# Decoder layer on one core: input and output row buffers from three to two

## The diff under test

Two of three buffers remain for the inputs (`xin`) and for the outputs (`x2`). A load of sequence n now waits for the first sum of n - 2 (before: n - 3), and the third load, n = 2, waits too. The write of `x2` for sequence n waits for the store of n - 2 (before: n - 3). The semaphores are counted by two instead of by three. The order of the instructions on every engine is the same.

```diff
-        xin = [sb(f"xin{i}", [P, C]) for i in range(3)]
+        xin = [sb(f"xin{i}", [P, C]) for i in range(2)]
...
-        x2 = [sb(f"x2_{i}", [P, C]) for i in range(3)]
+        x2 = [sb(f"x2_{i}", [P, C]) for i in range(2)]
...
             def next_x(n):
-                if n >= 3:
-                    e.wait_ge(sem("dve_x1"), n - 2)
-                load_x(n)
+                if n >= 2:
+                    e.wait_ge(sem("dve_x1"), n - 1)
+                    load_x(n)
 
             def load_x(n):
-                e.dma_start(xin[n % 3][:, :], x[n]).then_inc(sem(f"sp_x{n % 3}"), 16)
+                e.dma_start(xin[n % 2][:, :], x[n]).then_inc(sem(f"sp_x{n % 2}"), 16)
...
             def store(n):
                 e.wait_ge(sem("pool_y"), n + 1)
-                e.dma_start(out[n], x2[n % 3][:, :]).then_inc(sem(f"sp_out{n % 3}"), 16)
+                e.dma_start(out[n], x2[n % 2][:, :]).then_inc(sem(f"sp_out{n % 2}"), 16)
...
             def stats_q(n):
-                e.wait_ge(sem(f"sp_x{n % 3}"), 16 * (n // 3 + 1))
-                norm_stats("q", xin[n % 3][:, :])
+                e.wait_ge(sem(f"sp_x{n % 2}"), 16 * (n // 2 + 1))
+                norm_stats("q", xin[n % 2][:, :])
...
             def normalise_o(n):
                 e.wait_ge(sem("dve_rd"), n + 1)
                 e.wait_ge(sem("pe_ot"), n + 1)
-                if n >= 3:
-                    e.wait_ge(sem(f"sp_out{n % 3}"), 16 * (n // 3))
-                e.tensor_tensor(x2[n % 3][:, :].rearrange("p (h j d) -> p h j d", h=NKV, d=D),
+                if n >= 2:
+                    e.wait_ge(sem(f"sp_out{n % 2}"), 16 * (n // 2))
+                e.tensor_tensor(x2[n % 2][:, :].rearrange("p (h j d) -> p h j d", h=NKV, d=D),
```

More of the change, by code:

```diff
@@ L292, in store @@
                 e.wait_ge(sem("pool_y"), n + 1)
-                e.dma_start(out[n], x2[n % 3][:, :]).then_inc(sem(f"sp_out{n % 3}"), 16)
+                e.dma_start(out[n], x2[n % 2][:, :]).then_inc(sem(f"sp_out{n % 2}"), 16)
             def outputs_landed():
-                for i in range(3):
-                    e.wait_ge(sem(f"sp_out{i}"), 16 * len(range(i, NSEQ, 3)))
+                for i in range(2):
+                    e.wait_ge(sem(f"sp_out{i}"), 16 * NSEQ // 2)
             load("masks")
@@ L1389, in stats_f @@
                 e.wait_ge(sem("pool_x2"), n + 1)
-                norm_stats("f", x2[n % 3][:, :])
+                norm_stats("f", x2[n % 2][:, :])
             def stats_g(n):
@@ L1452, in first_sum @@
                     e.wait_ge(sem("pool_x2"), n - 1)
-                e.tensor_tensor(x1[n % 2][:, :], bank_y[:, :], xin[n % 3][:, :], ALU.add).then_inc(sem("dve_x1"), 1)
+                e.tensor_tensor(x1[n % 2][:, :], bank_y[:, :], xin[n % 2][:, :], ALU.add).then_inc(sem("dve_x1"), 1)
             def maxima(n, i):
@@ L2335, in normalise_q @@
                         e.wait_ge(sem(name), n)
-                e.activation(xn, xin[n % 3][:, :], ACT.Identity, bias=shift["q"][:, 1:2],
+                e.activation(xn, xin[n % 2][:, :], ACT.Identity, bias=shift["q"][:, 1:2],
                              scale=rstd["q"][:, 0:1]).then_inc(sem("act_xn"), 1)
@@ L2350, in normalise_f @@
                     e.wait_ge(sem("dve_res"), n - 1)
-                e.activation(a_bf[n % 2][:, :], x2[n % 3][:, :], ACT.Identity, bias=shift["f"][:, 1:2],
+                e.activation(a_bf[n % 2][:, :], x2[n % 2][:, :], ACT.Identity, bias=shift["f"][:, 1:2],
                              scale=rstd["f"][:, 0:1]).then_inc(sem("act_a"), 1)
@@ L2990, in with_bias @@
                     e.wait_ge(sem("sp_rows"), 16 * 4)
-                e.tensor_tensor(xin[n % 3][:, :], xin[n % 3][:, :], row["bo"][:, :], ALU.add).then_inc(sem("pool_xb"), 1)
+                e.tensor_tensor(xin[n % 2][:, :], xin[n % 2][:, :], row["bo"][:, :], ALU.add).then_inc(sem("pool_xb"), 1)
             def gate_parts(n):
@@ L3005, in second_sum @@
                 e.wait_ge(sem("dve_nm"), n + 1)
-                e.tensor_tensor(x2[n % 3][:, :], x2[n % 3][:, :], x1[n % 2][:, :], ALU.add).then_inc(sem("pool_x2"), 1)
+                e.tensor_tensor(x2[n % 2][:, :], x2[n % 2][:, :], x1[n % 2][:, :], ALU.add).then_inc(sem("pool_x2"), 1)
             def gelu_scale(n, i):
@@ L3015, in last_sum @@
                 e.wait_ge(sem("dve_res"), n + 1)
-                e.tensor_tensor(x2[n % 3][:, :], x2[n % 3][:, :], o_bf[:, :], ALU.add).then_inc(sem("pool_y"), 1)
+                e.tensor_tensor(x2[n % 2][:, :], x2[n % 2][:, :], o_bf[:, :], ALU.add).then_inc(sem("pool_y"), 1)
             def w12_scaled(n):
```

## The computation

```python
# x (32, 128, 512), ctx_512 (32, 128, 128)
x = x + _L0_attn_ref(_layernorm(x), ...)                 # recurrence; sum 1
x = x + _L0_xattn_ref(_layernorm(x), ctx_512, ctx_512)   # attention;  sum 2
x = x + _L0_ffn_ref(_layernorm(x), ...)                  # feed-forward; sum 3
# feed-forward:
x = bf16_round(inputs); residual = bf16_round(inputs)
h = mx_layernorm(x, ln_w, ln_b)
h = mx_linear(h, W1, b1); h = mx_gelu(h); h = mx_linear(h, W2, b2)
return bf16_round(residual + h)
```

## Where the time went without the edit

| | |
|---|---|
| median of 3 runs (lowest to highest) | 1337.96 us (1337.89 to 1340.46) |
| the profiled execution: its time, its span | 1337.89 us, 1336.1 us |
| granted TensorE clock, mean | 0.981 of full speed |
| TensorE busy | 1245.8 us, 93% of the span |
| VectorE busy | 1129.2 us, 85% |
| ScalarE busy | 799.7 us, 60% |
| GpSimd busy | 657.0 us, 49% |
| chain that ended last | PE 62%, DVE 14%, issue 8%, ACT 6%, POOL 4%, DMA 4% |

### Its profile

How to read it: one execution, slowest core, us unless ns; L and a number is a source line. 1 busy time by engine, 2 the same in 40 slices (tenths; PEclk the granted TensorE clock), 3 DMA queues, 4 the chain that set the end, 5 groups by cost and what they waited for, 6 DMA issues and landing times.

```text
span 1336.1 us, 34631 instructions
## 1 busy us (share of the span) xinstructions
PE 1245.8 (93%) x13352; PEld 795.8 (60%) x13352; DVE 1129.2 (85%) x1960; ACT 799.7 (60%) x1565; POOL 657.0 (49%) x700
## 2 busy tenths in 40 slices
PE   4788999999999999999999999999999999999864
PEld 4656555666665566666556666665566666556421
DVE  7899888888888888888788888888888889889885
ACT  3344657566666666666667666666766665666541
POOL 6768354555454444545444454444454544444332
PEclk9889999999999999999999999999999999999987
DMA  7664332222232222222222212223221222231222
GB/s 242 166 150 122 83 82 50 58 58 59 64 71 71 71 38 56 61 61 71 71 71 50 55 52 64 68 71 71 56 52 51 66 64 70 52 80 37 63 54 52
DMA packets 137331, 97.09 MB, mean 73 GB/s; under 512 B 108112, under 2 KB 110160, under 8 KB 136400
## 3 DMA queue, kind: packets, MB, share of 16 engines
q1 hardware_dynamic: 137168, 94.87, 28.0%
HBM read 37.16 MB, written 8.39 MB: 34 GB/s over the span
## 4 chain that ended last, share of the span: by engine, by line
PE 62%; DVE 14%; issue 8%; ACT 6%; POOL 4%; DMA 4%; SPq 1%; ACTq 0%; POOLq 0%; DVEq 0%
PE bank_b L549 15%; PE bank_a L549 7%; PE bank_a L539 7%; PE bank_y L603 6%; PE rt L618 5%; PE rt L631 4%; PE rt L568 3%; PE bank_o L637 2%; PE bank_y L667 2%; PE bank_o L595 2%; DVE amax_g L1500 2%; PE bank_a L658 2%; PE bank_b L658 2%; DMA xin<-x 2%; DVE att L1430 1%
## 5 line engine op out<-in xcount | busy, mean ns | idle before, releaser
L3011 POOL TENSOR_TENSOR gmem<-gmem,unit_g 128x1024 bf16<-128x1024 bf16 x64 | 125.9, 1968 | 246.2 <-DVE unit_g L1512 246.2
L1459 DVE TENSOR_REDUCE negm<-rt 128x16 f32<-128x2048 f32 x64 | 146.3, 2285 | 5.7 <-PE rt L618 3.5
L2433 ACT ACTIVATE pT<-rt 128x2048 f32<-128x2048 f32 x64 | 120.0, 1875 | 26.4 <-PE rt L631 20.5
L667 PE MATMUL bank_y<-w2q,gmem 128*128 128x512 bf16 x512 | 121.3, 389 | 8.6 <-DMA gmem<-gmem 8.6
L549 PE MATMUL bank_a<-mix_r,w_Wr 128*128 128x128 f32 x1024 | 124.1, 280 | 0.9 <-POOL mix_r L2970 0.9
L549 PEld LDWEIGHTS bank_a<-mix_r,w_Wr 128*128 128x128 f32 x1024 | 119.4, 195 | 7.8 <-issue 7.7
L549 PE MATMUL bank_b<-mix_g,w_Wg 128*128 128x128 f32 x1024 | 120.4, 276 | 1.1 <-POOL mix_g L2970 1.1
L549 PEld LDWEIGHTS bank_b<-mix_k,w_Wk 128*128 128x128 f32 x1024 | 118.6, 193 | 4.5 <-issue 3.5
L549 PE MATMUL bank_b<-mix_k,w_Wk 128*128 128x128 f32 x1024 | 119.8, 275 | 0.8 <-DMA w_Wk<-Wk 0.8
L603 PE MATMUL bank_y<-w_Wo,yT 128*128 128x512 f32 x256 | 116.3, 597 | 3.9 <-issue 2.4
L549 PEld LDWEIGHTS bank_b<-mix_g,w_Wg 128*128 128x128 f32 x1024 | 116.8, 192 | 4.0 <-issue 3.2
(11 more groups left out here) (186 smaller groups left out, 2808.4 us busy)
## 6 DMA issues: line engine op xcount, KB each, us to landing
qx<-qdense SPq DMA_DIRECT2D x64, 224.0 KB, 3.0
context<-ctx SPq DMA_DIRECT2D x32, 384.0 KB, 3.2
gmem<-w SPq DMA_DIRECT2D x16, 512.0 KB, 4.2
xin<-x SPq DMA_DIRECT2D x32, 256.0 KB, 3.6
out<-x SPq DMA_DIRECT2D x32, 256.0 KB, 3.2
vp<-vz SPq DMA_DIRECT2D x32, 128.0 KB, 3.1
odense<-oT SPq DMA_DIRECT2D x128, 32.0 KB, 1.9
pT<-Wv SPq DMA_DIRECT2D x1, 1024.0 KB, 9.1
```

The costliest lines, as they stand in the source:

```text
L667: done = e.matmul(bank_y[:, :], gqT[:, t, :], w2q[:, t, :], start=(t == 0), stop=(t == FT - 1))
L1459: e.tensor_reduce(negm[:, 0:H].rearrange("p (g a j) -> p g j a", g=4, a=2)[:, :, 2 * i:2 * i + 2, :], rt[:, :].rearrange("p (g j a s) -> p ...
L2433: e.activation(pT[:, :, :].rearrange("p g n -> p (g n)"), rt[:, :], ACT.Exp, scale=float(D) ** -0.5).then_inc(sem(f"act_ex{i}"), 1)
L3011: e.tensor_tensor(blocks(half), blocks(half), per_block(unit[f"g{i}"], 32), ALU.mult).then_inc(sem(f"pool_gsc{i}"), 1)
```

## Expected

TensorE was taken to bound the middle, with VectorE nearly as full. To 1338 us came 7 for the middle, 3 for the head and 1 for the tail: 1349 us, 8 times in 10 between 1340 and 1361; slower 0.89.

## Timing with the edit

The edit cost 1.1% of the run time.

The changed kernel takes 1352.59 us (median of 4 runs, 1351.16 to 1355.15) against 1337.93 us (4 runs): ratio 1.0108, 95% interval 1.0084 to 1.0132, so 1.1% slower, or 14.7 us. The profiled execution has a span of 1347.5 us, 11.4 us above that of before.

What follows compares the result with a forecast made beforehand.

Steps and rivals of the forecast that it cites:

- the main path: Middle: attention output's write waits 0.7 us for the store; GpSimd's second sum, statistics, hidden row, transpose, then TensorE move along.
- The term of the middle: Steady loop: the write's wait for the store leaves some 0.4 us in each of about 18 periods, 7 us.
- 0.3 us of slack: Middle, before TensorE: the estimated part of the write's 0.7 us delay that costs nothing, about 0.3 us per period.
- up to 1.2 with the semaphore: Middle, write of the attention output: its 0.7 us delay behind the store could reach 1.2 us with the semaphore.
- The inputs: Input loads wait for the first sum of two sequences earlier: nothing in the middle, 3 us head, 1 us tail.
- head and tail: Kernel's start and end: later input loads, in the head also holding up weight transposes, cost 3 us and 1 us.
- The period of the middle: Steady loop bounded by TensorE: a period near 39.4 us, in which VectorE is nearly as full.
- The other side: Stores land in 2.0 us, ahead of the write; head delays fall into VectorE's idle time: about 1338 us; within 0.2%: 0.08.

## Review

### Why the prediction was right, and which term was mis-sized

**The main cause.** Sequences pass through a steady loop of 18 periods, the middle. With two output buffers, VectorE's write of the attention output into such a buffer has to wait for a store that was issued only some 2.5 us earlier. That wait is 20.6 us in all in the middle. Where it is long, it delays the hidden row (the quantised input of the feed-forward part), then the row's transpose by DMA, and then TensorE's up-projection; where it is longer than 1.5 us, it also delays the row maxima of the attention scores, for which TensorE waits. Two output buffers alone made the kernel 0.82% slower, and both pairs 1.08%. With both pairs and the store moved one place up in the queue only 0.10% was left (interval -0.05 to 0.25%), and the wait had fallen from 21.9 us to 2.0 us. Unused third buffers, which restored all addresses, changed nothing (1.03% slower).

**The direction and the main path: right.** The prediction was 1349 us, and 1352.59 us were measured. It said that the store, with a median landing of 3.2 us, comes 0.7 us too late for the write, and that second sum, statistics, hidden row, transpose and TensorE follow. Eleven of the 18 waits were 0.63 to 0.77 us, and most of TensorE's new idle time stands in front of the up-projection that reads the transpose (8.8 us in 7 waits, against 1.1 us). Two branches of the path were missing from it: the way by the row maxima, 0.34 to 1.03 us of idle TensorE in the three periods with the longest waits, and the collision with GpSimd that is told below.

**The term of the middle was too small, and made up wrongly.** The prediction took one typical wait in each of 18 periods, subtracted 0.3 us of slack, and came to 18 x 0.4 = 7 us. The middle lost 11.5 us, and in another way:

- The slack is about 1.2 us, not 0.3. After a wait of 0.65 us TensorE took up the transpose 3.10 us after its issue, when 2.57 us would have done, so 0.5 us of slack was still left. The estimate rested on one period in which the transpose had landed late (4.11 us) in the kernel before; the usual landing there is 2.4 to 2.5 us. The eleven short waits therefore cost nothing.
- The landing is not one number. Seven waits were 1.55 to 2.53 us. Six of them came with a late store: four landings can be read, at 4.0 to 4.7 us, and the other two stores were followed by the write 4.4 and 5.1 us after their issue. The seventh came since the queries ahead of the store took 2.43 us to issue instead of 1.2. All of the middle's loss falls in these seven periods, 12.0 us. The spread was there to be read beforehand: in the trace of the kernel before, seven of the twelve stores of the middle whose landing can be read took 3.8 to 5.0 us.
- A long wait cost about all of its length, 1.7 us on average of 1.9, though 1.2 us of slack had been there. (The one that cost only 0.7 us fell where the kernel before had itself idled TensorE 0.59 us for a late transpose.) It pushed the last step of the hidden row on VectorE behind the start of a GpSimd product, and the step took 1.64 us instead of 0.69. That second delay eats what the slack had saved: 7 x 0.95 = 6.6 us. With the product held back until the step was over, in the changed kernel, the loss fell from 1.08% to 0.59% (0.2 to 0.8 points less by the two intervals), with waits for the store of the same length; in the kernel before, the same edit changed nothing (ratio 0.9999).
- The prediction let the delay grow "up to 1.2 with the semaphore". No run shows such a term: where the landing can be read, the write started 0.13 us after it.

The issue of the queries that took 2.43 us, from the timeline of the transfer queue after:

```profile
859.72 2.43 SPq L244 DMA_DIRECT2D qx<-qdense  x2
862.21 0.58 SPq L293 DMA_DIRECT2D out<-x  x1
```

The Trainium skill, page "SBUF — State Buffer", section "Who interferes with whom", states that a VectorE instruction with two SBUF inputs contends with a GpSimd instruction that reads SBUF, and that the order of issue decides which of the two blocks. The trace agrees: the step reads the row and its scales, started 0.20 us behind a product of 1.29 us, and ended 0.55 us after that product's end; in the kernel before, where it starts 1.07 us ahead of the product, it takes 0.69 us. The other order is seen once, in the changed kernel with unused third buffers: the step started 0.15 us ahead and kept its 0.69 us, and the product took 1.68 us instead of 1.27.

**The inputs: near.** The prediction gave them nothing in the middle and 3 + 1 us in head and tail. Two input buffers alone cost 0.17% (0.07 to 0.27%), about 2 us, and in their trace the middle is 0.6 us longer than before. The load of the fourth sequence was indeed held from 102.4 to 109.0 us, with the transposes of the weights behind it, and that of the seventh from 208.4 to 218.9. But at the next first sum (the residual sum after the recurrence, one per sequence) the kernel was only 0.55 us behind, 0.4 of it from before that load. From the first sum of sequence 0 to that of sequence 6, the five traces with two input buffers took 1.4 us more on average than the three with three (231.7 to 233.9 us against 230.8 to 231.8). The head has room that the prediction did not give it.

**Luck.** That the total came within 4 us owes something to it. Head and tail, for which 4 us stood in the sum, cost about 2, and in the profiled execution nothing (1.4 us lost, 1.5 us given back), while the middle cost 11.5 us instead of 7. The period of the middle was put near 39.4 us; it was 38.7 us on average, which enters no term.

**The other side.** The prediction's way to no loss was a store that lands in 2.0 us, ahead of the write. That did not occur at the 18 waits of the middle, as long as the queries' 448 KB were issued just before the store. Once the store was issued first, 2.0 us was the median landing, and the time nearly that of the kernel before.

**Open.** What makes a store land late is not proved. Transfers of the kernel after, 937 to 946 us, with one such store, issued at 940.3 us:

```profile
GB/s 123 259 382 423 287 41 0 0 0 0 0 0 0 0 82 273 273 319 291 218 373 273 328 364 200 82 82 9 9 9 27 27 27 9 0 0 0 0 0 0
q8 instruction: 1, 0.02, 0.9%
out<-x SPq DMA_DIRECT2D x1, 256.0 KB, 4.7
```

Nearly all is moved in the first half, and then a trickle of 9 to 27 GB/s ends the store. A 16 KB packet of the instruction queue q8 started 1.4 us after the store's issue. At all six late stores such a packet started 1.4 to 2.0 us after the issue. It also stood beside two stores with short waits, 0.69 and 0.77 us, but there it started 2.7 and 3.25 us after the issue, when the store was nearly or wholly landed. The traces of the seven kernels that keep the store behind the queries agree. In 17 periods of each middle, 44 stores had such a packet start between 0.25 us before their issue and 2.2 us after it, and they took 3.8 to 5.1 us to land; of the 57 others whose landing can be read, or told from the start of the write, 56 took at most 3.4 us and one 4.7. So the two go together, and the time of the packet matters. Whether the packet is the cause stays open: no run changed the instruction traffic.

### What to carry to other kernels

When a buffer is taken away, look for the transfer that the next write will now wait for, and count from its issue in the queue, not from the moment when its data are ready: one place further up in the queue was worth the whole buffer here. Size such a wait by the slack and by the spread of the landing times, not by the median alone: waits of 0.7 us were free, and those above 1.5 us cost nearly their full length. A delay also shifts instructions against those of the other engines, so look for instructions that take longer than before with the same shape; VectorE's busy time, 8 us up at an equal count, was the sign here.

### What the runs showed of the hardware

- One VectorE instruction (128x512, bf16 from f16, with a second operand of scales in SBUF) took 0.69 us alone and 1.64 us when a GpSimd product of 1.29 us, 128x512 f32, had begun 0.20 us before it, in every one of seven cases. Begun 0.15 us ahead of the product it took 0.69 us, and the product 1.68 us.
- A store of 256 KB right behind 448 KB of queries landed in about 3.2 us, in some periods in 3.8 to 5.1; issued ahead of them, in 2.0 us at the median.
- The stores of 3.8 us and more went with a 16 KB instruction packet that started between 0.25 us before their issue and 2.2 us after it, 44 of 45 cases in seven traces. This is a coincidence in time; no run tested it.
